# A new order of work around the change of halves of a state-space scan, and two bursts of products with V in the attention ahead of it

## The diff under test

Four things. (1) `AV_KEYS`: the products with V go out as two bursts of 32 instead of 24, 24 and 16. (2) y is transposed into columns 128 to 255 of bank 6, its own bank, no longer in the ring; the next half's products wait until y is normalised. (3) ScalarE loads the one table set that has Exp and Ln ahead of softplus. (4) The loop over halves is unrolled on ScalarE and VectorE, with softplus of the second half among the last additions of the first; the products of dt lie in banks 0, 2, 6 and 4, and the first begins behind the third scan of n = 15; the deferred products come in order at two a step, the last eight at the start of the second half; the load of the kept part of the sum is in three parts; and GpSimd's last additions of the first half stand among its products of the second.

```diff
+DT_BANK = (0, 2, 6, 4)
...
     for t in range(ALL):
         order += [("dve", t), ("act", t)]
-        if t >= 2 * HALF - 1 and t % HALF == HALF - 1:
-            order.append(("y", t // HALF - 1))
-    return order + [("y", ALL // HALF - 1)]
+    return order
...
-AV_KEYS = ((0, 1, 2), (3, 4, 5), (6, 7), ())
+AV_KEYS = ((0, 1, 2, 3), (), (4, 5, 6, 7), ())
...
-ROW = 8
-FLIP_LAG, MOVE_LAG = 6, 6
+PRODUCTS, PER_STEP, MOVE_LAG = 16 * NT, 2, 6
+LATE = PRODUCTS - 8
+
+
+def deferred_at(m):
+
+    return m // PER_STEP if m < LATE else NS * DL + 2
...
                     if r == 1:
+                        sp.wait_ge(*s_gp.at(b, NU - 1))
+                        sp.nop(nofuse=True)
+                        sp.dma_start(acc[:, 0:NT:2, 512:1024], du_keep.rearrange("p (n d) -> p n d", n=NT)[:, 0:NT:2, :]
+                                     ).then_inc(s_dul[0].sem, 16)
+                        load_wq_wk()
+                    if r == 2:
                         sp.wait_ge(*s_gp.at(b, NU))
                         sp.nop(nofuse=True)
+                        sp.dma_start(acc[:, 1:5:2, 512:1024], du_keep.rearrange("p (n d) -> p n d", n=NT)[:, 1:5:2, :]
+                                     ).then_inc(s_dul[1].sem, 16)
+                    if r == 3:
                         sp.wait_ge(*s_ga.at(b, 16 * NT // 2))
                         sp.nop(nofuse=True)
-                        sp.dma_start(acc[:, :, 512:1024], du_keep.rearrange("p (n d) -> p n d", n=NT)
-                                     ).then_inc(s_dul.sem, 16)
-                        load_wq_wk()
+                        sp.dma_start(acc[:, 5:NT:2, 512:1024], du_keep.rearrange("p (n d) -> p n d", n=NT)[:, 5:NT:2, :]
...
                 add_part(NS - 2, 0)
-                add_part(NS - 1, 1)
-                add_projected(NT // 2 - 1)
                 for r in range(NS, 2 * NS):
                     for dl in range(DL):
                         inject(r, dl)
+                        if r == NS and dl == 1:
+                            add_part(NS - 1, 1)
+                        if r == NS + 1 and dl == 2:
+                            add_projected(NT // 2 - 1)
...
+                nc.scalar.preload_act_table_set("natural_log_exp_and_others")
...
+                def soft(n):
+
+                    act.wait_ge(*s_dm.at(b, n + 1))
+                    act.nop(nofuse=True)
+                    nc.scalar.activation(dtmp[:, n % DL, :], dtmp[:, n % DL, :], ACT.Exp).then_inc(s_de.sem, 1)
+                    act.wait_ge(*s_de.at(b, n + 1))
+                    act.nop(nofuse=True)
+                    nc.scalar.activation(dtmp[:, n % DL, :], dtmp[:, n % DL, :], ACT.Ln, bias=1.0).then_inc(s_dl.sem, 1)
+
+                def decay_tile(dg, r, dl):
+                    k = (dg * NS + r) * DL + dl
+                    if r == 0:
+                        act.wait_ge(*s_dt.at(b, dg * DL + dl + 1))
+                        act.nop(nofuse=True)
+                    act.wait_ge(*s_h.at(b, k - 1))
+                    act.nop(nofuse=True)
+                    a_col = r + (dg * DL + dl) * NS
+                    nc.scalar.activation(banks(2 * (dl % 2)), dT[:, dl, :], ACT.Exp, scale=negA[:, a_col:a_col + 1]
+                                         ).then_inc(s_da.sem, 1)
...
-                    for pair in (0, 2):
-                        for dl in (pair, pair + 1):
-                            act.wait_ge(*s_dm.at(b, dg * DL + dl + 1))
-                            nc.scalar.activation(dtmp[:, dl, :], dtmp[:, dl, :], ACT.Exp).then_inc(s_de.sem, 1)
-                        if pair:
-                            decay(0, (0, 1))
-                        for dl in (pair, pair + 1):
-                            act.wait_ge(*s_de.at(b, dg * DL + dl + 1))
-                            nc.scalar.activation(dtmp[:, dl, :], dtmp[:, dl, :], ACT.Ln, bias=1.0).then_inc(s_dl.sem, 1)
-                    decay(0, (2, 3))
-                    decay(1)
...
+                soft(0)
+                soft(1)
+                decay_tile(0, 0, 0)
+                soft(2)
+                decay_tile(0, 0, 1)
+                soft(3)
+                decay_tile(0, 0, 2)
+                decay_tile(0, 0, 3)
+                for r in range(1, NS):
+                    decay(0, r)
+                scale_by_c(0, NS - 2, NT - 1, 0)
+                for i in moves_at(NS * DL, NS * DL + 8):
+                    move_unit(i)
+                soft(4)
+                scale_by_c(0, NS - 1, 1, 1)
+                soft(5)
+                scale_by_c(0, NS - 1, 3, 1)
+                decay_tile(1, 0, 0)
+                scale_by_c(0, NS - 1, 5, 1)
+                scale_by_c(0, NS - 1, 7, 1)
+                decay_tile(1, 0, 1)
+                soft(6)
+                decay_tile(1, 0, 2)
+                soft(7)
+                decay_tile(1, 0, 3)
+                act.wait_ge(*s_zs.at(b, 16 * ZU))
+                act.nop(nofuse=True)
+                for r in range(1, NS):
+                    decay(1, r)
...
-                                        ps[:, ring_bank("y", half), 0:P].rearrange("p (c l) -> p c l", l=HD),
+                                        ps[:, 6, P:2 * P].rearrange("p (c l) -> p c l", l=HD),
...
+                dt_and_dtu(0)
+                clip(2)
+                dt_and_dtu(1)
+                clip(3)
+                scan(0, 0, 0, 0)
+                dt_and_dtu(2)
+                scan(0, 0, 0, 1)
+                dt_and_dtu(3)
+                scan(0, 0, 0, 2)
+                scan(0, 0, 0, 3)
+                with dve.Fori(0, NS // 2 - 1) as i:
+                    for q in (1, 0):
                         for dl in range(DL):
-                            scan(r, q, dl)
-                            add(r - 1, 2 * dl)
-                    dt_and_dtu(0)
-                    dt_and_dtu(1)
-                    scan(0, 0, 0)
-                    dt_and_dtu(2)
-                    scan(0, 0, 1)
-                    dt_and_dtu(3)
-                    scan(0, 0, 2)
-                    scan(0, 0, 3)
-                    if dg == 0:
-                        with dve.Fori(0, NS // 2 - 1) as i:
-                            scan_and_add(i * 2 + 1, 1)
-                            scan_and_add(i * 2 + 2, 0)
-                        scan_and_add(NS - 1, 1)
-                    else:
-                        dve.wait_ge(*s_dul.at(b, 16))
-                        for r in range(1, NS):
-                            scan_and_add(r, r % 2)
-                    for n in range(0, NT, 2):
-                        add(NS - 1, n)
-                        if dg + 1 < DG and n in (4, 6):
-                            clip((dg + 1) * DL + (n == 6))
+                            scan(0, i * 2 + (2 - q), q, dl)
+                            add(0, i * 2 + (1 - q), 2 * dl)
+                for dl in range(DL):
+                    scan(0, NS - 1, 1, dl)
+                    add(0, NS - 2, 2 * dl)
+                clip(4)
+                clip(5)
+                add(0, NS - 1, 0)
+                add(0, NS - 1, 2)
+                dt_and_dtu(4)
+                add(0, NS - 1, 4)
+                dt_and_dtu(5)
+                add(0, NS - 1, 6)
+                clip(6)
+                scan(1, 0, 0, 0)
+                dt_and_dtu(6)
+                clip(7)
+                scan(1, 0, 0, 1)
+                dt_and_dtu(7)
+                scan(1, 0, 0, 2)
+                scan(1, 0, 0, 3)
+                dve.wait_ge(*s_dul[0].at(b, 16))
+                for r in range(1, NS):
+                    for dl in range(DL):
+                        scan(1, r, r % 2, dl)
+                        add(1, r - 1, 2 * dl)
...
+                            if half:
+                                pe.wait_ge(*s_yn.at(b, half))
...
-                        ring_free("y", half)
-                        nc.tensor.transpose(ps[:, ring_bank("y", half), 0:P], yT[:, half % 2, :], ident[:, :]
+                        nc.tensor.transpose(ps[:, 6, P:2 * P], yT[:, half % 2, :], ident[:, :]
...
-                    if dg:
-                        pe.wait_ge(*s_acc.at(b, dg * NS * DL))
-                        pe.wait_ge(*s_ev.at(b, dg * NS * DL))
-                        pe.wait_ge(*s_ge.at(b, NU))
-                    project_dt(dg * DL + 2)
-                    project_dt(dg * DL + 3)
...
+                project_dt(2)
+                project_dt(3)
...
+                        if r == NS - 1:
+                            project_dt(DL + 1)
...
+                            if r == NS - 2 and n == NT - 1:
+                                pe.wait_ge(*s_h.at(b, (r + 1) * DL + 3))
+                                project_dt(DL)
                             if dg == 0:
                                 deferred_step(r * DL + step)
                             if dg:
                                 front_step(b + 1, (r - NS) * DL + step)
-                            if r == NS - 1 and step in (1, 2):
```

(184 more changed lines are left out.)

39 lines of the change are left out of this document (7 added, 32 removed).

## What the kernel has to compute

```python
# layer 0, attention: B=8, T=1024, D=512, H=16, head size 32
q, k, v = xn @ q_w + q_b, xn @ k_w + k_b, xn @ v_w + v_b      # xn = layer_norm(x)
att = softmax(einsum('bnhl,bmhl->bnmh', q, k) + mask_term, axis=2)
y = einsum('bnmh,bmhl->bnhl', att, v)
x = x + silu(layer_norm(y) * (1 + scale) + shift) @ out_w + out_b
# layer 1, Mamba: DI=1024, N=16, DT_RANK=64
u, z = split(xn @ in_proj_w.T); u = silu(causal_conv4(u))
dt_r, B, C = split(u @ x_proj_w.T)
dt = softplus(dt_r @ dt_proj_w.T + dt_proj_b)
h = h * exp(dt * A) + (dt * u) * B                            # scan over t, for each of 16 n
y = sum_n(h * C) + u * D_param
out = x + gate * ((y * silu(z)) @ out_proj_w.T)
```

## Where the time went without the edit

| | |
|---|---|
| median of 3 runs | 7056.02 us (7052.95 to 7059.61) |
| the profiled execution, its own time | 7056.06 us |
| its span in the profile | 7054.2 us |
| mean granted TensorE clock | 0.945 of full |
| busy: TensorE matmuls | 6300.6 us, 89% |
| busy: VectorE | 5911.7 us, 84% |
| busy: ScalarE | 4676.3 us, 66% |
| busy: GpSimd | 3153.6 us, 45% |

### Its profile

How to read it: one execution, slowest core, us unless ns; L and a number is a source line. 1 busy time by engine, 2 the same in 40 slices (tenths; PEclk the granted TensorE clock), 3 DMA queues, 4 the chain that set the end, 5 groups by cost and what they waited for, 6 DMA issues and landing times.

```text
span 7054.2 us, 136215 instructions
## 1 busy us (share of the span) xinstructions
PE 6300.6 (89%) x43360; PEld 3962.4 (56%) x43360; DVE 5911.7 (84%) x7137; ACT 4676.3 (66%) x6657; POOL 3153.6 (45%) x1541
## 2 busy tenths in 40 slices
PE   6998899988999889989799898998899988999888
PEld 2664457644575546745467455764457544575544
DVE  0787988789897998979888799888988799897985
ACT  2665668567685677847777467765768667685674
POOL 0105871067601775019730388105771067601873
PEclk9999899998999989999899999999899998999989
DMA  3525884368923687237862388525884368923786
GB/s 143 165 81 160 192 209 125 108 162 187 235 76 137 160 200 209 73 134 177 202 181 91 131 197 204 148 87 158 187 209 126 116 159 188 239 68 132 169 195 166
DMA packets 437182, 1108.91 MB, mean 157 GB/s; under 512 B 50185, under 2 KB 50313, under 8 KB 432225
## 3 DMA queue, kind: packets, MB, share of 16 engines
q1 hardware_dynamic: 256672, 671.49, 29.1%
q0 software_dynamic: 161344, 394.81, 28.4%
q10 hardware_dynamic: 18432, 33.56, 1.3%
HBM read 581.17 MB, written 250.10 MB: 118 GB/s over the span
## 4 chain that ended last, share of the span: by engine, by line
PE 62%; issue 14%; DVE 7%; DMA 6%; POOL 5%; ACT 4%; DVEq 0%; SPq 0%; ACTq 0%; POOLq 0%
PE ps L1245 38%; PE ps L1490 10%; PE ps L1354 7%; POOL area_s L699 5%; DMA area_acc<-area_w 4%; PE ps L1295 4%; ACT area_h L839 2%; DMA z_keep<-z_st 2%; DVE area_s L1065 2%; DVE area_h L1182 1%; PE ps L1297 1%; ACT area_s L830 1%; DVE area_dt L1170 1%; PE ps L1439 1%; DVE area_u L1173 1%
## 5 line engine op out<-in xcount | busy, mean ns | idle before, releaser
L699 POOL TENSOR_TENSOR area_s<-area_u,area_s 128x1024 f32<-128x1024 f32 x1024 | 2539.9, 2568 | 553.2 <-DVE area_u L1173 386.6
L1182 DVE TENSOR_TENSOR_SCAN area_h<-ps,area_s 128x1024 f32<-128x1024 f32 x1024 | 2335.2, 2280 | 58.3 <-POOL area_s L699 44.9
L1490 PEld LDWEIGHTS ps<-ident,area_h 128*128 128x128 f32 x8192 | 954.4, 146 | 917.7 <-DVE area_acc L1192 524.9
L830 ACT ACTIVATE area_s<-area_s,negmax 128x1024 f32<-128x1024 f32 x1024 | 1177.7, 1150 | 421.9 <-DVE negmax L1065 421.1
L1490 PE MATMUL ps<-ident,area_h 128*128 128x128 f32 x8192 | 1153.7, 286 | 300.6 <-DVE area_h L1182 205.7
L1065 DVE CUSTOM_DVE_ANT_0 area_s<-ps,area_dt 128x1024 f32<-128x1024 f32 x1024 | 1243.3, 1215 | 113.9 <-PE ps L1245 113.9
L686 POOL TENSOR_TENSOR area_s<-area_s 128x1024 f32<-128x1024 f32 x64 | 176.2, 2753 | 2504.5 <-ACT area_s L874 2504.5
L901 ACT ACTIVATE ps<-area_dt,negA 128x1024 f32<-128x1024 f32 x1024 | 1146.3, 1120 | 221.9 <-DVE area_h L1182 108.0
L887 ACT ACTIVATE area_w<-ps,C_nat 128x512 f32<-128x512 f32 x1024 | 704.4, 688 | 733.2 <-PE ps L1490 685.6
L1354 PE MATMUL ps<-ident,area_s 128*128 128x128 f32 x8192 | 1129.0, 276 | 17.3
L1354 PEld LDWEIGHTS ps<-ident,area_s 128*128 128x128 f32 x8192 | 939.6, 142 | 246.7 <-ACT area_h L839 74.2
(11 more groups left out here) (126 smaller groups left out, 5555.5 us busy)
## 6 DMA issues: line engine op xcount, KB each, us to landing
area_acc<-area_w POOLq DMA_DIRECT2D x256, 1024.0 KB, 8.9
area_s<-b_rows SPq DMA_DIRECT2D x256, 512.0 KB, 5.2
q_stack<-qk_keep SPq DMA_DIRECT2D x520, 128.0 KB, 2.8
k_stack<-qk_keep SPq DMA_DIRECT2D x520, 128.0 KB, 3.1
qk_keep<-q_stack SPq DMA_DIRECT2D x144, 256.0 KB, 4.9
qk_keep<-k_stack SPq DMA_DIRECT2D x144, 256.0 KB, 4.9
area_s<-z_keep SPq DMA_DIRECT2D x72, 512.0 KB, 4.5
y_keep<-area_acc POOLq DMA_DIRECT2D x8, 4096.0 KB, 15.1
```

The lines of the kernel that those rows point to most:

```text
L699: pool.tensor_tensor(dbu[:, dl % 2, :], U[:, k // (NS * DL) * DL + dl, :], bb[:, q, :], ALU.mult).then_inc(s_dbu.sem, 1)
L830: nc.scalar.activation(S[:, t % SR, :], S[:, t % SR, :], ACT.Exp, scale=-1.0, bias=negmax[:, t % TILES:t % TILES + 1], accum_out=den[:, t ...
L1182: v.tensor_tensor_scan(out=hs[:, q, dl, :], data0=banks(2 * (dl % 2)), data1=dbu[:, dl % 2, :], initial=0.0, op0=ALU.mult, op1=ALU.add).th ...
L1490: last = nc.tensor.transpose(ps[:, 4 + n % 2, dl * P:(dl + 1) * P], hs[:, r % 2, dl, n * P:(n + 1) * P], ident[:, :])
```

## Expected

TensorE was taken to bound the attention stage, busy 265.67 of 273 us. Gains of 50 + 80 + 32 = 162 us, shaded to 156 for new small waits, gave 6900 us, range 6825 to 6985.

## Timing with the edit

Run time went down by 2.4%.

| | before | after |
|---|---|---|
| median, same chip | 7055.46 us (7052.95 to 7059.61) | 6883.61 us (6880.99 to 6891.34) |
| span in the profile | 7054.2 us | 6879.5 us |
| mean granted TensorE clock | 0.945 | 0.953 |
| ScalarE's table loads for softplus and decay | 72 | 8 |

The ratio is 0.9759, 95% interval 0.9744 to 0.9773: about 172 us less. Its marks are the mask operation ahead of the first scores, the first step of the convolution, the first addition of a half, the end of the last scan of the first half, and the last addition of the second half.

The account below looks back on a forecast made before the run.

Parts of the forecast that it names:

- the attention: Attention stage, bound by TensorE: net 0.2 us a half, 256 times, about 50 us gained.
- the change of halves: Between first and second half: 10 of VectorE's 12.6 us idle come back, eight times, 80 us.
- the start of the first half: Start of first half: the ready dt tile fills 4.3 idle us; 4 us, eight times, 32.
- small waits: Whole kernel: the sum of 162 us is shaded to 156 for new small waits.
- Bursts: Attention, products with V: three bursts to two gives about 0.25 us per half, with about 0.2 for entering a burst.
- y out of the ring: Attention: transposes behind y's take 1.35 instead of 1.04 us because of the three-bank ring; that 0.3 goes.
- the new wait: Attention, ahead of the next half's first burst: y's normalisation, behind one more VectorE reduction, comes 0.35 us too late.
- TensorE's transposes pacing the additions: Change of halves: these transposes still pace the additions, so 10 of the 12.6 us idle are expected back.
- three things: Change of halves: dt products ahead of last additions, softplus between them without table loads, GpSimd's last additions behind its first products.
- without table loads: Change of halves: the next half's clips, exponentials and logarithms run between the last additions without table loads; no separate size.
- The other side: Attention: too few banks to even out TensorE's steps; half about 9.2 us, 166 us more, about 7110 us; slower 0.06.

## Review

### Why the prediction was right in sum, and which terms were off

The forecast was 6900 us, as 50 us from the attention, 80 from the change of halves and 32 from the start of the first half, less 6 for small waits. The kernel went from 7055.5 to 6883.6 us. By stage it gained 68, 75 and 35 us, and the rest of the halves took 4 back.

**The main cause.** Almost no work was removed; the gain is time lost between pieces of work, in three places. In the attention, which TensorE bounds, two bursts of products with V instead of three save 0.32 us in each of 256 halves of a head: with three bursts alone put back the kernel took 6967.0 us, 83 more, and 81 of them stood in the attention. At the change of halves VectorE's idle time fell from 13.2 to 4.5 us a sequence. Before, 12.6 us of it were waits for TensorE, which did products of dt and deferred products (those of the gated output of the sequence before, and z) between the transposes for the last additions; in the new order, which starts the second half's softplus among these additions, 3.6 us of such waits are left. At the start of the first half the ready dt tile goes first, ahead of the clips (the opening step of softplus) that wait for TensorE, and the stretch is 4.4 us a sequence shorter.

**Bursts.** The step said that one burst fewer is worth 0.25 us, from rows in which 8 more products cost 0.21 us and a burst costs 0.2 besides. It measured 0.32, so this term was too small, and it was put together wrongly: the 0.2 for the entry measured 0.14, and the 0.05 that was left for the transposes ahead measured 0.18. These transposes take 0.97 us from start to start with a burst behind them and 0.79 with scores behind them. The kernel before has only one kind of step without a burst, that in which y's transpose follows, with 0.87 us, so its rows could not show the 0.79.

**y out of the ring.** The step said: 0.3 us saved at the transposes, 0.35 given back at the new wait. Both were seen. With y put back in the ring of three banks, and the wait away, the kernel took 6864.8 us, 19 less than the changed kernel: the ring costs 0.30 us a half, the wait 0.40. The wait was argued from the order on VectorE, where y's normalisation stands behind a reduction of 1.2 us, and that is what it is: with the normalisation moved ahead of that reduction, a half fell from 8.28 to 7.88 us, the attention by 86 us and the kernel to 6799.7. So this part of the change was a small loss that hid under the gain of the bursts. The 50 us forecast for the attention were 68: the bursts gave more than was put down for them, and y's move cost 0.10 us a half instead of 0.05.

**Change of halves.** The step gave 10 of the 12.6 us of idle time back, eight times. The stretch became 9.4 us shorter, 8.7 of them idle time. One step on the way missed: the forecast kept TensorE's transposes pacing the additions. They did so before, where VectorE waited 9.3 us a sequence for them ahead of four additions; after the change 0.84 us of that is left, and most of the remaining wait for TensorE is 2.54 us for a product of dt ahead of a clip. The step named three things: the earlier products of dt, no table loads, and GpSimd's additions behind its products. They do not add up as separate gains. With GpSimd's last addition of the odd pieces put back alone the change of halves took 6.1 us more; with the automatic table loads put back alone it took 5.9 more, 12.0 together where only 9.4 were gained. Yet the one table set alone, in the kernel before, gained nothing (7059.5 against 7054.9 us). Its VectorE waited for TensorE ahead of the last additions and the clips, for up to 3.90 us, and never for ScalarE behind the clips. The loads became a cost only where the new order had put softplus on VectorE's path. The forecast wrote "without table loads" beside the order and did not say whether it meant a gain or a condition; it is a condition.

The Trainium skill, "ScalarE: Activation LUTs", section "Table sets: the hidden batching unit", says that logarithm and exponential together need one load, of the set that has both. The traces agree: loads for softplus and decay are 9 a sequence before, and 1 after, with that set loaded by hand. The same page of the Trainium skill, section "What ACT_TABLE_LOAD costs", has 1283 ns for the load, which the rows show, and a drain of about 1380 ns besides, which they don't: in the kernel with the automatic loads the logarithm starts at 4148.45 us, 1.29 us behind the start of its load at 4147.16, and the load itself 1.12 us behind the start of the exponential ahead of it, whose own duration is 1.04. For this kernel the measured 1.29 us holds.

**Start of the first half.** The step put 4 us a sequence, 32 in all, on starting with the ready dt tile; 35.4 were measured. VectorE's waits for TensorE of 2.17 and 1.57 us ahead of the third and fourth clip are gone. The table set has no part in it: with the automatic loads put back the stretch stays at 792.6 us. No run took this order alone away, so that it is the cause is read from the rows.

**The other side.** The feared outcome was that TensorE's steps, put at 2.5 and 1.4 us in turn, could not be evened out against VectorE's 1.9, so that a half would take 9.2 us. They measured 2.37 us with a burst and 1.51 without, and a half takes 8.28, and 7.88 without the wait. So the banks at hand were enough; no run varied their number.

**What stays open.** The first half beyond its start is 3.5 us longer over eight sequences, and no run looked at that; with the one table set alone in the kernel before it was 3.0 us longer too, so the order need not be the reason. TensorE's own part of the new order was not tried by itself either: the earlier products of dt, the eight deferred products moved behind the change of halves, and the load of the kept sum in three parts. The rows show that VectorE's waits for TensorE went with them, but not which of them did it.

### What to carry to other kernels

Where TensorE bounds a stage, count how often its work changes between column tiles and the whole array, and time each kind of step by the starts of what follows it, since the records overlap. When a buffer gets a new home, look at which wait replaces the old one and where the operation that ends it stands in its engine's order: here the trade lost 19 us as made, and moving that operation one place earlier gained 84. And test a cheap aid such as one table set in the order that it is meant for: alone it was worth nothing, and in the new order 53 us hung on it.

### What the runs showed of the hardware that was not expected

- Eight 128x128 transposes take 0.79 us from start to start when scores follow, 0.87 when y's transpose follows behind them, and 0.97 when products in four column tiles follow; one burst fewer is 0.32 us less.
- Where a logarithm behind an exponential needed another table set, ScalarE's load took 1.28 us and the logarithm started 1.29 us behind the load's start, with no idle time besides.
- TensorE's steps of about 2.4 and 1.5 us in turn ran against VectorE's of 1.92 (busy for 23.04 us in 12 steps) at TensorE's mean, 7.88 / 4 = 1.97 us a step, once the wait for y's normalisation was gone.
